# The row of score maxima reaches the queries by two DMAs through DRAM instead of through TensorE and ScalarE

### What is the reference?

```python
# layer 0: attention of every token to every token of its image, d = 24
q = tensor @ w_q; k = tensor @ w_k; v = tensor @ w_v
scores = einsum('bqd,bkd->bqk', q, k)
beta = softmax(scores, axis=-1)
x = gamma * (einsum('bqk,bkd->bqd', beta, v) @ w_o) + tensor
# layer 1: layer norm, one of 4 scan directions chosen for each image,
# fc1, depthwise convolution of 3 taps, gelu, fc2, residual
```

### What was edited?

TensorE's four transposes of `NM` into PSUM and ScalarE's copy of that row into `QA` are gone, with the waits that guarded their PSUM bank. SyncE now writes `NM` to a row of 512 numbers in DRAM, waits until that has landed, and loads the row into partition 0 of `QA`. It does so behind the residual's load in each chunk, and behind the first query loads for the first chunk of an image. TensorE waits for that load where it waited for ScalarE's copy.

```diff
-        NM = sb("NM", [P, TC])
+        NM = sb("NM", [P, TC], F32R)
...
+        row = nc.dram_tensor("row", (1, CH), F32, kind="Internal").ap()
...
+            def maximum_row(b, j):
+
+                sp.wait_ge(nm_ready, b * NCH + j + 1)
+                carry(sp)
+                sp.dma_start(row.rearrange("a (t p) -> p (a t)", p=P), NM[:, :].bitcast(F32),
+                             allow_slow_non_contiguous=True).then_inc(row_out, 16)
+
+                sp.wait_ge(row_out, b * (16 * NCH) + (j * 16 + 16))
+                sp.dma_start(QA[0:1, bass.ds(j * CH, CH)].bitcast(F32), row).then_inc(row_in, 16)
...
                     if k == 1:
                         residual(b, j)
+                        maximum_row(b, j + 1)
                 if tiles < 2:
                     residual(b, j)
+                    if isinstance(j, int) and j == NCH - 2:
+                        maximum_row(b, j + 1)
...
             first_window(0)
+            maximum_row(0, 0)
...
                 first_window(b + 1)
+                maximum_row(b + 1, 0)
                 store(b, NCH - 2)
...
-            def maximum_row(b, j):
-
-                act.wait_ge(mrow_done, b * NCH + j + 1)
-                nc.scalar.activation(QA[0:1, bass.ds(j * CH, CH)], PS[0:1, row_bank(j), :], ACT.Copy).then_inc(qm_ready, 1)
...
-                    if with_max and t == 17:
-                        maximum_row(b, j + 1)
...
-            def maximum_row(b, j):
-                pe.wait_ge(nm_ready, b * NCH + j + 1)
-                for t in range(TC):
-                    ins = nc.tensor.transpose(PS[0:1, row_bank(j), t * P:(t + 1) * P], NM[:, t:t + 1], ident[:, :])
-                ins.then_inc(mrow_done, 1)
...
-                pe.wait_ge(qm_ready, b * NCH + j + 1)
+                pe.wait_ge(row_in, b * (16 * NCH) + (j * 16 + 16))
...
-                            if q == 4:
-                                maxima(2 * q + 1)
-                            if q == 4 and units:
-                                if with_out:
-
-                                    pe.wait_ge(x1_ready, b * (2 * NCH) + j * 2 + 2)
-                                maximum_row(b, j + 1)
                             if with_out and q == 7:
                                 transpose_xn(b, j - 1, 1)
-                            if q != 4:
-                                maxima(2 * q + 1)
+                            maxima(2 * q + 1)
...
                 project_out(NCH - 2, 0)
-                if n is not None:
-
-                    pe.wait_ge(h_ready, b * (NCH * M1) + (NCH * M1 + M1))
-                    maximum_row(n, 0)
                 project_out(NCH - 1, 1)
...
-            maximum_row(0, 0)
             with pe.Fori(0, B - 1) as b:
```

More of the change, by code:

```diff
@@ L137, in conv_seq_two_layers @@
         early_moved = sem("early_moved")
-        mrow_done = sem("mrow_done")
-        qm_ready = sem("qm_ready")
+        row_out = sem("row_out")
+        row_in = sem("row_in")
         s2_done = sem("s2_done")
@@ L192, in score_bank @@
             return (4, 5, 0, 1)[t % 4] if isinstance(j, int) and j == NCH - 1 else 4 + t % 2
-        def row_bank(j):
-            return 3 if isinstance(j, int) and j == 0 else 7
         def hidden_bank(m):
@@ L437, in turn, with attend @@
                     copy_xnt(b, NCH - 1, 1)
-            def maximum_row(b, j):
-                act.wait_ge(mrow_done, b * NCH + j + 1)
-                nc.scalar.activation(QA[0:1, bass.ds(j * CH, CH)], PS[0:1, row_bank(j), :], ACT.Copy).then_inc(qm_ready, 1)
-            def attend(b, j, with_max, with_out):
+            def attend(b, j, with_out):
                 for t in range(NT):
@@ L457, in attend @@
                             copy_xnt(b, j - 1, 0 if t == 27 else 1)
-                    if with_max and t == 17:
-                        maximum_row(b, j + 1)
             def attention(b):
-                maximum_row(b, 0)
-                attend(b, 0, True, False)
+                attend(b, 0, False)
                 with act.Fori(1, NCH - 1) as j:
-                    attend(b, j, True, True)
-                attend(b, NCH - 1, False, True)
+                    attend(b, j, True)
+                attend(b, NCH - 1, True)
             def hidden_chunk(b, c, s):
@@ L864, in transpose_xn @@
                     pe.wait_ge(x1_ready, b * (2 * NCH) + j * 2 + 4)
[L865 to L869, removed]
                     pe.wait_ge(xn_ready, b * NT + j * TC + (TC + 1))
```

### What does the profiler show before the change?

The page is one execution under the profiler, slowest core; times in us unless marked ns, Lnnn a source line. Parts: engine busy times, 40 slices in busy tenths (PEclk is TensorE's granted clock), DMA queues, the critical chain, the costliest instruction groups (busy, mean ns, idle before and its releaser), DMA issues. The chain is left out here.

```text
span 2879.4 us, 47965 instructions
## 1 busy us (share of the span) xinstructions
PE 2677.8 (93%) x12860; PEld 1499.6 (52%) x12860; DVE 1963.1 (68%) x2885; ACT 1902.2 (66%) x3324; POOL 472.4 (16%) x1164
## 2 busy tenths in 40 slices
PE   6999899998999988999889998899998999999978
PEld 3454465544655446554565545655455554565536
DVE  5786587855777467784767846787477884777725
ACT  3577656775567755777557775577755777557755
POOL 0122101321012310222102220023200223002220
PEclk8999999999999999999999999999999999999989
DMA  3000210012100121001210011100211002010001
GB/s 96 23 26 23 76 40 28 26 30 68 48 27 20 30 74 44 26 25 38 59 45 25 26 50 52 46 21 25 72 35 41 26 18 83 27 42 23 22 6 44
DMA packets 140936, 112.06 MB, mean 39 GB/s; under 512 B 9546, under 2 KB 135466, under 8 KB 140810
## 3 DMA queue, kind: packets, MB, share of 16 engines
q1 hardware_dynamic: 140810, 110.35, 13.3%
HBM read 51.60 MB, written 25.17 MB: 27 GB/s over the span
## 5 line engine op out<-in xcount | busy, mean ns | idle before, releaser
L551 DVE TENSOR_REDUCE MP<-PS 128x1 f32<-128x1024 f32 (+1 forms) x1024 | 1222.3, 1219 | 421.4 <-PE PS L833 419.0
L450 ACT ACTIVATE PE_<-PS 128x512 f32<-128x512 f32 x2048 | 1104.8, 594 | 409.2 <-PE PS L916 400.0
L916 PE MATMUL PS<-QA,KA 128*128 (+1 forms) x2048 | 732.4, 438 | 20.6 <-ACT PE_ L450 13.5
L833 PE MATMUL PS<-KA,QC 128*128 128x512 f32 (+1 forms) x2048 | 664.7, 431 | 19.0 <-issue 14.7
L916 PEld LDWEIGHTS PS<-QA,KA 128*128 128x128 f32 x2048 | 349.1, 190 | 553.1 <-ACT PE_ L450 464.1
L888 PE MATMUL PS<-PE_,V 128*32 128x512 f32 x4096 | 550.2, 609 | 0.1
L833 PEld LDWEIGHTS PS<-KA,QC 128*128 128x128 f32 x2048 | 378.2, 193 | 131.7 <-issue 45.3
L1014 PE MATMUL PS<-XNT,W 96*128 (+1 forms) x768 | 364.9, 628 | 19.9 <-issue 19.9
L325 POOL TENSOR_TENSOR TMP<-ST 128x4 f32<-128x4 f32 x192 | 35.9, 203 | 1922.4 <-DVE ST L582 1922.4
L1043 PE MATMUL PS<-W,T 128*128 128x192 f32 x1536 | 284.0, 339 | 39.3 <-DVE X L720 26.9
L1043 PEld LDWEIGHTS PS<-W,T 128*128 128x128 f32 x1536 | 265.4, 198 | 63.1 <-ACT T L487 56.1
(11 more groups left out here) (81 smaller groups left out, 1772.9 us busy)
## 6 DMA issues: line engine op xcount, KB each, us to landing
XL<-in_x SPq DMA_DIRECT2D x64, 384.0 KB, 3.7
XR<-in_x SPq DMA_DIRECT2D x64, 384.0 KB, 3.3
out_x<-X SPq DMA_DIRECT2D x64, 384.0 KB, 2.6
QC<-QA SPq DMA_DIRECT2D x208, 64.0 KB, 1.9
QA<-QA SPq DMA_DIRECT2D x64, 128.0 KB, 2.3
KA<-KA SPq DMA_DIRECT2D x64, 128.0 KB, 2.4
QC<-QA SPq DMA_DIRECT2D x8, 384.0 KB, 3.0
W<-in_fc SPq DMA_DIRECT2D x2, 288.0 KB
```

Of the source, the lines that this page charges most:

```text
L450: nc.scalar.activation(PE_[:, t % PS_SLOTS, :], PS[:, score_bank(j, t), :], ACT.Exp).then_inc(exp_done, 1)
L551: nc.vector.tensor_reduce(where, PS[:, bank:bank + 2, :], AX.XY, ALU.max).then_inc(max_done, 1)
L833: ins = nc.tensor.matmul(PS[:, bank + h, :], QC[:, slot * P:(slot + 1) * P], keys, start=True, stop=True)
L916: nc.tensor.matmul(PS[:, score_bank(j, t), :], KA[:, t * P:(t + 1) * P], QA[:, bass.ds(j * CH, CH)], start=True, stop=True).then_inc(s2_do ...
```

### How long did it take before?

| | |
|---|---|
| time, median of 3 runs | 2887.43 us (2882.75 to 2889.41) |
| profiled execution: span (no time of its own is given beside it) | 2879.4 us |
| instructions | 47965 |
| busy TensorE matmul / weight load | 2677.8 us (93%) / 1499.6 us (52%) |
| busy VectorE / ScalarE / GpSimd | 1963.1 us (68%) / 1902.2 us (66%) / 472.4 us (16%) |
| DMA engines, mean busy share of the main queue | 13.3% |

### What was expected?

TensorE was taken to set the time where the change acts; 48 x 0.32 = 15 us gained, less 5 us latency at the start, gave 10 us. Predicted 2876 us, range 2864 to 2888.

### Faster or slower?

About level: a run takes 0.28% more time than it did.

The changed kernel takes 2891.77 us (median of 14 runs, 2889.47 to 2897.32) against 2884.71 us before (14 runs). The ratio is 1.0028, 95% interval 1.0019 to 1.0036: slower by about 7 us, where 10 us of gain had been forecast. The profiled execution has a span of 2887.6 us, against 2879.4 us.

What follows compares the result with a forecast made beforehand.

Steps and rivals of the forecast that it cites:

- 15 us from TensorE's transposes: In the first six chunks of each image, 48 of 64 hand-overs each save TensorE 0.32 us, 15 us in all.
- 5 us for latency at the program's start: Only at the program's start is the row's added latency exposed, costing about 5 us.
- the latency taken from another transfer: Both new DMAs land like a load of x, 512 pieces of 768 bytes, 3.7 us; two make 7.4 us.
- should just fit: At the image boundary the row is made about 9 us before it is needed, against 7.4 us for two landings.
- The rival named: 4-byte pieces use few DMA engines, transfers take 16 us; TensorE waits 3 us before 48 chunks; about 3050 us; slower 0.15.
- not at all in chunk 7: In each image's seventh chunk the maxima end early and the exponentials limit, so its hand-over gains nothing.
- 13 us were said to be free: Inside a chunk the row is ready at 590.48 and first needed at 603.54; two landings of 7.4 us leave 5 us.

### Why was the prediction wrong?

The forecast was 10 us of gain: 15 us from TensorE's transposes, less 5 us for latency at the program's start. Measured was a loss of 7 us, ratio 1.0028 with an interval of 1.0019 to 1.0036.

**The main cause is the landing of the write of the row into DRAM.** It is 2 KB in 512 pieces of 4 bytes that are neighbours there, and lands 8.2 us after its issue (7.1 to 11.1). TensorE waits for the row wherever too little work lies between: 14.6 us at the program's start and 5.0 to 5.4 us at each of the seven image boundaries, 50.5 us in the trace. With the row laid out so that a piece has 16 bytes, the write landed in 2.3 us, the boundary waits for the row were gone, and the kernel took 0.9930 of the time before (0.9909 to 0.9950). That kernel leaves out the right order of the maxima: each query has that of another query of its chunk subtracted, which the softmax cancels as long as no exponential overflows or vanishes; its waits and all other transfers are the same. With the 512 pieces of 4 bytes and the right order kept but the pieces set 64 bytes apart, it landed in 2.5 us and one execution took 2865.1 us against 2884.4. So neither DRAM itself nor the number of pieces is the price, but pieces side by side.

**The step that failed: the latency taken from another transfer.** The prediction took the landing of a load of 512 pieces of 768 bytes, 3.7 us, for each of the two new transfers, 7.4 us in all, and from it said that the row "should just fit" at the image boundary, where it is made about 9 us ahead of its use. Measured there from the making of the row to its use are 14.0 us (median): 1.7 us until SyncE has issued four query loads and comes to the write, 8.6 us until the load can be issued (11.1 at most), 3.7 us for the load and the start of the scores. The load was about as estimated, the write into DRAM more than twice as dear, and the turn in SyncE's program order had been left out. The seven turns grew by 30.0 us, forecast 0; the start by 12.0 us, forecast 5.

The transfer's own records showed nothing of this. In the changed kernel a write was issued at 463.8 us; this is the DMA traffic from 464.9 to 473 us in 40 slices, and the write's landing time:

```profile
DMA  9960000000000000000000000000000000000000
GB/s 304 104 9 0 0 0 0 0 0 0 0 0 0 0 0 0 0 0 0 0 0 0 0 0 0 0 0 0 0 0 0 0 0 0 0 0 0 0 0 0
```

```profile
row<-NM SPq DMA_DIRECT2D x1, 2.0 KB, 7.7
```

All pieces are taken up between 464.95 and 465.57, within 0.6 us, and then no DMA engine is busy for six microseconds until the landing is reported at about 471.5. The busy share of the queue rises from 13.3% to 13.9% and tells nothing: the time lies behind the last piece, in the completion. The 16 increments of the write's semaphore come one by one: at the second image's boundary 7.7 to 11.1 us after its issue at 436.88, and with 16-byte pieces 1.4 to 1.9 us after its issue at 431.94. The Trainium skill, "DMA: Bandwidth & Descriptors", section "Anatomy of one DMA — SWDGE (gpsimd) path", says of DMAs that GpSimd issues that the semaphore is raised only when the target memory has confirmed the last byte, that this is most of a fixed cost of about 2.0 us, and that it is heaviest for HBM. The DMAs here are issued by SyncE; the order of events agrees, and so does the size for pieces of 16 bytes (2.3 us) and for pieces apart (2.5 us), while for neighbouring pieces of 4 bytes the measured 8.2 us decides. The same page of the Trainium skill, section "Rules for kernel authors", says that a non-contiguous last dimension becomes one descriptor for each element; the trace agrees, with 43,422 packets of 4 bytes against 8,966 before, of which 64 x 512 = 32,768 are the pieces.

**The rival named, few DMA engines and 16 us for the transfers, did not happen as a mechanism.** The pieces were taken up in 0.6 us. Nor did the two transfers take its 16 us: at the boundaries 12.3 us pass from the write's issue to the scores (8.6 and 3.7). Its sign was right, its place not: inside the chunks the row came in time in the changed kernel's first trace, and the boundaries paid. Its sum was off besides: 48 x 3 us, some 7 us at each of seven boundaries and some 14 us at the start, less the 15 us, make about 3080 us and not 3050.

**The gain was sized right.** 0.32 us was forecast for each of 48 hand-overs; the group of key tiles that held the transposes shrank by 0.39 us in chunks 1 to 6, and not at all in chunk 7, as forecast. That is 18.6 us instead of 15. The group behind it grew by 0.03 us, so a whole chunk (2 to 6) got 0.36 us shorter.

**The slack inside a chunk was misread as comfortable.** 13 us were said to be free against 7.4. In the changed kernel the load is issued 7.7 to 8.7 us after the write (medians by chunk), and a chunk that waits for it begins some 3.5 us later still, which leaves about 1 us of 12.9. When only the first row of each image went back to the transposes, the writes landed about 1 us later, 25 of the 56 chunks began late, 18.8 us of waits, and the kernel stayed at 2892.4 us, ratio 1.0023. With pieces of 16 bytes in the same mixture the waits were gone and the ratio was 0.9932 (0.9914 to 0.9950). The first of these two runs alone would have read as if putting the boundaries back gained nothing.

**What softened the loss was not forecast either.** The first chunks of the images got shorter by 12.9 us, 3.1 of it from hand-overs (8 x 0.39). The rest lies in their first eight key tiles, 72.6 us for the eight images before and 62.7 us after. In six images the kernel before has a gap of 2.2 to 2.7 us there that the profile gives to "issue", and a 16 KB packet of a queue that the profile calls "instruction" runs into each of these gaps (from 435.97 to 437.73 in the gap of 436.33 to 439.05); the granted clock over these tiles is 0.68 to 0.82 in these images. In the changed kernel this packet falls into the wait for the row (447.28 to 448.61 in the wait of 444.02 to 449.45), and the gap is gone, while the clock behind the wait is low as well (0.53 to 0.71). In the kernel with 16-byte pieces, which does not wait there, a gap of 1.3 to 1.8 us stays, the clock is 1.00 in six of eight images, and the sum is the same, 62.3 us. Where the transposes were back at the boundary, with 16-byte pieces elsewhere, the sum is 71.4 us. The first eight key tiles of the second image, before, after and with 16-byte pieces (window; busy us and count of TensorE, weight loads, VectorE, ScalarE, GpSimd; granted clock; DMA share; GB/s):

```profile
435.60:446.24 10.64, 7.67 (x24) 4.56 (x24) 4.40 (x4) 4.34 (x8) 0.00 (x0) 0.68 0.14 41
```

```profile
449.45:456.78 7.33, 7.07 (x24) 4.15 (x25) 4.16 (x4) 4.34 (x8) 0.00 (x0) 0.71 0.34 106
```

```profile
440.03:447.69 7.66, 5.66 (x25) 2.93 (x25) 4.16 (x4) 4.35 (x8) 0.00 (x0) 1.00 0.20 58
```

So two different things came to the same sum: with the wait there is no gap but a low clock, and without transposes or wait there is a shorter gap and mostly the full clock. That the packet makes the gap, and why the gap is shorter without the transposes, was not tried.

Another 8.6 us lie in the last chunk of each image. There TensorE waits 1.34 us for ScalarE in both kernels, and before the change the granted clock behind that wait fell to the lower level, 1.2 GHz, in six of the eight images. One stretch of the kernel before, then the same work after the change, in the same columns:

```profile
649.20:652.70 3.50, 3.50 (x15) 1.51 (x15) 0.95 (x1) 1.69 (x4) 3.20 (x2) 0.52 0.00 0
```

```profile
657.60:661.10 3.50, 3.50 (x26) 1.36 (x24) 0.95 (x1) 2.78 (x6) 3.29 (x2) 1.00 0.00 0
```

In 3.5 us TensorE issues 15 matmuls at the clock of 0.52 and 26 at 1.00. The kernel with 16-byte pieces throughout and the one with pieces apart, 20 us faster than before, have the slow stretch again in five images each (176.2 us for the eight chunks), and the changed kernel itself, run once more, had it in three (173.4 us). So these 8.6 us differ between two executions of the same kernel: they are luck, and no merit of the change.

What stays open: whether the pieces hold each other up because they share 64 bytes of DRAM, or because the whole row is 2 KB instead of 32 KB when they stand apart; only one distance was run. The 2 KB alone are not it, since the 16-byte pieces fill the same 2 KB.

### What carries over to other kernels?

Taking a small job off a full engine is worth what the trace shows in that engine's stream (here 0.39 us a time), but the latency of the new way has to fit at the place with the least slack, and that was here the boundary (about 9 us) and not the inner loop (13 us); count the queue's program order and both completions there. A DMA that writes single numbers side by side into DRAM can land far later than its pieces are taken up: write runs (16 bytes were enough here) or set them apart (64 bytes here), and take the landing time from a transfer of the same shape. Before a part of a change is put back to see what it costs, look at how near the other parts are to being late.

### What did the runs show of the hardware?

- 512 pieces of 4 bytes into 2 KB of DRAM: landing 8.2 us (7.1 to 11.1). The same pieces 64 bytes apart: 2.5 us. 128 pieces of 16 bytes into the same 2 KB: 2.3 us (1.4 to 3.4). In all of them the pieces themselves show 7 to 9 ns each in the records.
- Gathering 512 numbers that stand 64 bytes apart from DRAM into one partition took 3.7 us from issue to landing, less than writing them side by side.
- From the issue of the same write to the point where SyncE could go on passed 7.7 to 8.7 us (medians by chunk) in the changed kernel and 8.3 to 9.9 us in the one whose first rows went by the transposes again; the cause is not shown.
- A wait of 1.34 us of TensorE was followed by a stretch at 1.2 GHz in six of eight images of the kernel before, and in the changed kernel in none of eight in one execution and in three of eight in another.
- Each of six gaps of TensorE of 2.2 to 2.7 us that the profile gives to "issue" overlaps a 16 KB packet of an instruction queue; whether one makes the other was not tried.
